# Norms, routing rows and rank sums rearranged in an adaLN block with linear attention and routed experts

### Which function is being tuned?

```python
# x [2, 2048, 256]; c [2, 256]; 16 heads of 16; 32 experts of width 128, top 4
mod = (_silu(c) @ wmod).reshape(2, 6, 1, -1)
sa, ca, ga, sb, cb, gb = (mod[:, i] for i in range(6))
ga = (2 * (ga >= 0) - 1) * jnp.maximum(jnp.abs(ga), 0.25)      # gb likewise
h = _layernorm(x) * (1 + ca) + sa
# causal linear attention of h:
#   q, k, v = split(h @ w.T);  k_exp = exp(k * scale) + 1e-6;  k_norm = cumsum(k_exp over time)
#   qs = softmax(q * scale per head) / k_norm
#   carry += k_exp (outer) v;  y_t = qs_t . carry_t;  out = y @ w_out
x = x + ga * attention(h)
h = _layernorm(x) * (1 + cb) + sb
# routed experts of h:
#   scores = softmax(h @ Wg);  weights, indices = top_k(scores, 4)
#   expert e takes its first C = 4 * P // 32 pairs in order of tokens:
#     out = silu(h @ W1[e]) * (h @ W3[e]) @ W2[e], times the pair's weight, added to its token
#   z = silu(h @ Ws1) * (h @ Ws3) @ Ws2   (shared expert, every token)
x = x + gb * (y + z)
```

### What does the change do?

The first norm (statistics, power and n1) gets a stage of its own, ta, one step ahead of t0, so the pipeline has seven stages. n1 moves on VectorE from in front of the reciprocal of k_norm to behind qT. The second norm is made on VectorE as rows, with shift and scale as rows of the modulation (`h2_mid`, then `h2`); ScalarE only copies the transposed tile out of PSUM, and copies the row from `h2` in place of a transpose back on TensorE. One VectorE reduction adds the four choice matrices into `taken`, and each rank sum takes one product with it in place of four. The rows of the modulation are made by matmuls of 512 columns, and the column form of the second norm's modulation is gone.

```diff
-STAGES = 6
+STAGES = 7
...
-    loop(3, TB // 2, 0)
-    for step in range(TB, TB + 6):
+    loop(4, TB // 2, 0)
+    for step in range(TB, TB + 8):
...
# GpSimd
-                if t0:
-                    ge_all(gp, (s["ln1_var_d"], t0.n + 1), (s["n1_d"], t0.n))
+                if ta:
+                    ge_all(gp, (s["ln1_var_d"], ta.n + 1), (s["n1_d"], ta.n))
                     gp.tensor_tensor(ln1_rstd[:, :], ln1_var[:, :], minus_half[:, :], ALU.pow).then_inc(s["ln1_rstd_d"], 1)
...
# TensorE
-                for h, chunk in ((0, 2), (1, 5)):
-                    for j in range(KD):
-                        mm = pe.matmul(ps[:, A_BANK + 2 * b + h, 0:D], c_wide[:, j, b, :],
-                                       wmod_sb[:, j, chunk * D:(chunk + 1) * D], start=(j == 0), stop=(j == KD - 1))
+                for h in range(2):
+                    for j in range(KD):
+                        mm = pe.matmul(ps[:, A_BANK + 2 * b + h, :], c_wide[:, j, b, :],
+                                       wmod_sb[:, j, 512 * (h + 1):512 * (h + 2)], start=(j == 0), stop=(j == KD - 1))
...
-            for i in range(2):
-                for o in range(KD):
-                    for j in range(KD):
-                        at = (3 + i) * D + P * o
-                        mm = pe.matmul(ps[:, S_BANK, 4 * i + 2 * o:4 * i + 2 * o + 2], wmod_sb[:, j, at:at + P], c_silu[:, j, :],
-                                       start=(j == 0), stop=(j == KD - 1))
-            mm.then_inc(s["modcol2_mm"], 1)
...
             def to_rank(t5, weights):
-                for k in range(TOPK):
-                    mm = pe.matmul(ps[:, S_BANK, D:D + E], weights[:, :], chosen[:, t5.p, k, :], start=False, stop=True,
-                                   skip_group_check=True)
-                return mm
+                return pe.matmul(ps[:, S_BANK, D:D + E], weights[:, :], taken[:, t5.p, :], start=False, stop=True,
+                                 skip_group_check=True)
...
-                if t4:
-
-                    if t2:
-                        ge(pe, s["att_raw"], 2 * t2.n + 1)
-                    for j in range(KD):
-                        mm = pe.transpose(ps[:, A_BANK, j * P:(j + 1) * P], h2T[:, t4.p, j, :], ident[:, :])
-                    mm.then_inc(s["rowT_mm"], 1)
                 if t5:
-                    ge(pe, s["chosen_d"], t5.n + 1)
+                    ge(pe, s["taken_d"], t5.n + 1)
                     to_rank(t5, before_bf).then_inc(s["rank_mm"], 1)
...
-                    ge(pe, s["n2_d"], t3.n + 1)
-                    for j in range(KD):
-                        mm = pe.transpose(ps[:, KV_BANK, j * P:(j + 1) * P], n2[:, j * P:(j + 1) * P], ident[:, :])
-                    mm.then_inc(s["n2T_mm"], 1)
+                    ge(pe, s["h2_d"], t3.n + 1)
+                    for j in range(KD):
+                        mm = pe.transpose(ps[:, KV_BANK, j * P:(j + 1) * P], h2[:, j * P:(j + 1) * P], ident[:, :])
+                    mm.then_inc(s["h2T_mm"], 1)
...
# ScalarE
-                    for j in range(KD):
-                        i = act.activation(h2T[:, t4.p, j, :], ps[:, KV_BANK, j * P:(j + 1) * P], ACT.Identity,
-                                           bias=modcol2[:, 0, j, t4.b:t4.b + 1], scale=modcol2[:, 1, j, t4.b:t4.b + 1])
-                    i.then_inc(s["h2T_d"], 1)
+                    act.copy(h2T[:, t4.p, :, :].rearrange("p j t -> p (j t)"), ps[:, KV_BANK, 0:D]).then_inc(s["h2T_d"], 1)
...
-                    act.copy(row[:, t4.p, 0:D], ps[:, A_BANK, 0:D]).then_inc(s["row_d"], 1)
+                    act.copy(row[:, t4.p, 0:D], h2[:, :]).then_inc(s["row_d"], 1)
...
-                if t3:
-                    ge(act, s["ln2_shift_d"], t3.n + 1)
-                    ge(act, s["n2T_mm"], t3.n)
-                    act.activation(n2[:, :], x_of(t3.n), ACT.Identity, bias=ln2_shift[:, :], scale=ln2_rstd[:, :])\
-                        .then_inc(s["n2_d"], 1)
...
# VectorE: once, at the start
+            dve.tensor_copy(modrow[:, :, 1, :], mod_rows[:, :, 1, :])
+            dve.tensor_scalar(modrow[:, :, 2, :], mod_rows[:, :, 2, :], 1.0, None, ALU.add).then_inc(s["modrow_done"], 1)
...
# VectorE: in each step (bn_stats, bn_aggr and ln1_var of the first norm go from t0 to ta where they stand)
-                if t0:
-                    ge(dve, s["ln1_rstd_d"], t0.n + 1)
-                    ge(dve, s["nT_d"], t0.n)
-                    dve.tensor_scalar(n1[:, :], x_of(t0.n), ln1_mv[:, 0:1], ln1_rstd[:, :], ALU.subtract, ALU.mult)\
-                        .then_inc(s["n1_d"], 1)
...
+                    dve.scalar_tensor_tensor(out=h2_mid[:, :], in0=x_of(t3.n), scalar=ln2_mv[:, 0:1], in1=modrow[:, t3.b, 2, :],
+                                             op0=ALU.subtract, op1=ALU.mult).then_inc(s["h2_mid_d"], 1)
...
                 if t3:
                     ge(dve, s["ln2_rstd_d"], t3.n + 1)
-                    ge(dve, s["n2_d"], t3.n)
-                    dve.scalar_tensor_tensor(out=ln2_shift[:, :], in0=ln2_mv[:, 0:1], scalar=-1.0, in1=ln2_rstd[:, :],
-                                             op0=ALU.mult, op1=ALU.mult).then_inc(s["ln2_shift_d"], 1)
+                    ge(dve, s["h2T_mm"], t3.n)
+                    ge(dve, s["row_d"], t3.n)
+                    ge(dve, s["h2_mid_d"], t3.n + 1)
+                    dve.scalar_tensor_tensor(out=h2[:, :], in0=h2_mid[:, :], scalar=ln2_rstd[:, :], in1=modrow[:, t3.b, 1, :],
+                                             op0=ALU.mult, op1=ALU.add).then_inc(s["h2_d"], 1)
...
+                if ta:
+                    ge(dve, s["ln1_rstd_d"], ta.n + 1)
+                    ge(dve, s["nT_d"], ta.n)
+                    dve.tensor_scalar(n1[:, :], x_of(ta.n), ln1_mv[:, 0:1], ln1_rstd[:, :], ALU.subtract, ALU.mult)\
+                        .then_inc(s["n1_d"], 1)
                 if t4:
                     ge(dve, s["idx_d"], t4.n + 1)
                     ge(dve, s["rest_mm"], t4.n - 1)
                     dve.tensor_tensor(chosen[:, t4.p, :, :], expert_no[:, :, :],
                                       row[:, t4.p, EXPERT:EXPERT + TOPK].unsqueeze(2).to_broadcast([P, TOPK, E]),
                                       ALU.is_equal).then_inc(s["chosen_d"], 1)
+                    ge(dve, s["chosen_d"], t4.n + 1)
+                    with nc.allow_low_precision(reason="zero or one"):
+                        dve.tensor_reduce(taken[:, t4.p, :], chosen[:, t4.p, :, :].rearrange("p k e -> p e k"), AX.X, ALU.add)\
+                            .then_inc(s["taken_d"], 1)
```

More of the change, by code:

```diff
@@ L119, in fixed @@
         body(*[fixed_tile(step - s) for s in range(STAGES)])
-    for step in range(0, 6):
+    for step in range(0, 8):
         fixed(step)
@@ L129, in loop @@
                 body(*[looped_tile(step, pair, s, batch) for s in range(STAGES)])
-    loop(3, TB // 2, 0)
-    for step in range(TB, TB + 6):
+    loop(4, TB // 2, 0)
+    for step in range(TB, TB + 8):
         fixed(step)
-    loop(TB // 2 + 3, NT // 2, 1)
+    loop(TB // 2 + 4, NT // 2, 1)
     for step in range(NT, NT + STAGES - 1):
@@ L205, in adaln_kernel @@
         ws2_gated = sb("ws2_gated", [P, B, KD, D])
-        modrow = sb("modrow", [P, B, 2, D])
+        modrow = sb("modrow", [P, B, 4, D])
         modcol = sb("modcol", [P, 2, KD, B])
-        modcol2 = sb("modcol2", [P, 2, KD, B])
         ident = sb("ident", [P, P])
@@ L232, in adaln_kernel @@
         wmod_sb = view(KD, 6 * D)
-        g_size = view(B * 2, D)
+        g_size = view(B, 2, D)
         phase(7424)
@@ L239, in adaln_kernel @@
         qm = view(KD, 2, P); qT = view(2, KD, P); kT = view(2, KD, P)
-        att = view(PAIRS, KD, 2, P); yT = view(KD, P); h2T = view(2, KD, P); n2 = view(D)
+        att = view(PAIRS, KD, 2, P); yT = view(KD, P); h2T = view(2, KD, P); h2 = view(D); h2_mid = view(D)
         phase(6400)
@@ L249, in adaln_kernel @@
         ln2_stats = sb("ln2_stats", [P, 6]); ln2_mv = sb("ln2_mv", [P, 2]); ln2_var = sb("ln2_var", [P, 1])
-        ln2_rstd = sb("ln2_rstd", [P, 1]); ln2_shift = sb("ln2_shift", [P, 1])
+        ln2_rstd = sb("ln2_rstd", [P, 1])
         row = sb("row", [P, 2, ROW])
@@ L254, in adaln_kernel @@
         e_top = sb("e_top", [P, TOPK]); chosen = sb("chosen", [P, 2, TOPK, E], BF16)
+        taken = sb("taken", [P, 2, E], BF16)
         slot_of = sb("slot_of", [P, TOPK, E]); slot = sb("slot", [P, TOPK]); kept = sb("kept", [P, TOPK])
@@ L306, in adaln_kernel @@
             att_mm att_raw y_mm y_out ds_mm state_d proj_mm x1_d
-            ln2_stats_d ln2_mv_d ln2_var_d ln2_rstd_d ln2_shift_d n2_d n2T_mm h2T_d logit_mm logits_d rowT_mm row_d
-            top_d top_at_d top_neg_d e_all_d e_top_d idx_d chosen_d rank_mm rest_mm slot_of_d slot_d kept_d
-            e_rec_d weight_d slot_i_d modcol2_mm modcol2_d sums_clear
+            ln2_stats_d ln2_mv_d ln2_var_d ln2_rstd_d h2_mid_d h2_d h2T_mm h2T_d logit_mm logits_d row_d
```

(73 more changed lines are left out.)

### What does the profiler show before the change?

One profiled execution on the slowest core, in us unless ns is written; L12 is line 12 of the kernel. 1 busy time (PEld: TensorE's weight loads), 2 busy tenths in 40 slices (PEclk: granted clock), 3 DMA queues, 4 the chain that ended last, 5 costly groups with the idle time before them and its releaser, 6 DMA issues.

```text
span 781.6 us, 19900 instructions
## 1 busy us (share of the span) xinstructions
PE 691.1 (88%) x4772; PEld 518.4 (66%) x4773; DVE 491.1 (63%) x2297; ACT 448.9 (57%) x1140; POOL 387.5 (50%) x468
## 2 busy tenths in 40 slices
PE   5689999999899999998395999999999999979990
PEld 5357666666566666666244788888888788845550
DVE  2467777787577877775243565656565566528774
ACT  1258777877578777776221666666666666630100
POOL 2001455544555444444462566666566566547666
PEclk9589999999899999999597999999999999998996
DMA  9994221111121111113146555555555455439984
GB/s 293 308 303 155 72 72 70 64 58 67 59 73 65 59 63 63 70 70 125 71 155 183 157 158 152 154 157 156 160 157 160 145 159 158 131 110 324 318 290 143
DMA packets 73829, 111.54 MB, mean 143 GB/s; under 512 B 11447, under 2 KB 56380, under 8 KB 73793
## 3 DMA queue, kind: packets, MB, share of 16 engines
q1 hardware_dynamic: 57088, 72.15, 30.7%
q0 software_dynamic: 14592, 36.87, 13.0%
q10 hardware_dynamic: 2112, 2.10, 0.8%
HBM read 63.47 MB, written 51.78 MB: 147 GB/s over the span
## 4 chain that ended last, share of the span: by engine, by line
PE 42%; DMA 4%; issue 4%; SPq 2%; POOL 2%; DVE 1%; ACT 1%; POOLq 0%; DVEq 0%; ACTq 0%
PE ps L785 17%; PE ps L807 8%; PE ps L657 6%; PE ps L800 4%; PE ps L667 2%; PE ps L794 2%; DMA pair_rows<-work,dest 1%; DMA w<-pair_rows 1%; DMA slots<-row,slot_i 1%; SPq L364 1%; POOL slots L528 1%; POOL w L559 1%; DMA slots<-no_row 1%; SPq L356 0%; DMA work<-slots 0%
## 5 line engine op out<-in xcount | busy, mean ns | idle before, releaser
L551 POOL DMA_INDIRECT pair_rows<-work,dest x160 | 156.7, 979 | 122.5 <-issue 95.0
L785 PE MATMUL ps<-w,work 128*128 x640 | 166.3, 383 | 0.8 <-ACT work L929 0.3
L528 POOL DMA_INDIRECT slots<-row,slot_i x128 | 125.4, 979 | 61.9 <-issue 56.5
L785 PEld LDWEIGHTS ps<-w,work 128*128 128x128 f32 x640 | 122.0, 192 | 19.3 <-issue 2.9
L807 PE MATMUL ps<-w2e,work 128*128 x320 | 95.9, 382 | 0.9 <-DVE work L1227 0.7
L1227 DVE COPY work<-ps 128x128 f32<-128x128 f32 x160 | 46.9, 293 | 77.7 <-PE ps L794 76.0
L936 ACT ACTIVATE work<-ps,wt 128x256 f32<-128x256 f32 x160 | 75.7, 473 | 15.0 <-PE ps L807 2.7
L926 ACT ACTIVATE work<-ps 128x128 f32<-128x128 f32 x160 | 44.3, 277 | 64.1 <-PE ps L785 64.1
L524 POOL TENSOR_TENSOR ln_rstd<-ln_var,minus_half 128x1 f32<-128x1 f32 x32 | 17.6, 550 | 114.0 <-issue 75.2
L929 ACT COPY work<-ps 128x256 f32<-128x256 f32 x160 | 59.5, 372 | 25.0 <-PE ps L800 16.2
L832 ACT ACTIVATE work<-ps 128x1024 f32<-128x1024 f32 x64 | 65.4, 1023 | 12.7 <-PE ps L626 12.7
(11 more groups left out here) (178 smaller groups left out, 1420.3 us busy)
## 6 DMA issues: line engine op xcount, KB each, us to landing
work<-slots SPq DMA_DIRECT2D x160, 136.0 KB
w<-pair_rows SPq DMA_DIRECT2D x32, 512.0 KB, 4.7
w2e<-in_L_ffn_W_dram SPq DMA_DIRECT2D x1, 4096.0 KB, 23.8
h2T_dram<-work SPq DMA_DIRECT2D x32, 128.0 KB, 1.8
out_dram<-w SPq DMA_DIRECT2D x32, 128.0 KB, 3.7
x_all<-in_L_attn_x_dram SPq DMA_DIRECT2D x3, 1280.0 KB, 12.9
pair_rows<-work,dest POOLq DMA_INDIRECT x160
slots<-no_row SPq DMA_DIRECT2D x17, 136.0 KB, 3.1
```

What stands on the lines that cost most here:

```text
L528: gp.indirect_dma_start(slots, bass.IndirectOffsetOnAxis(ap=slot_i[:, t5.p, k:k + 1], axis=0), row[:, t5.p, :], None).then_inc(scattered[t ...
L551: gp.indirect_dma_start(pair_rows, bass.IndirectOffsetOnAxis(ap=dest[:, q, :], axis=0), yb[:, q % 4, :], None, bounds_check=N * TOPK - 1, ...
L785: mm = pe.matmul(ps[:, 2 + q % 2, 0:2 * HE], xbT[:, q, j, :], w13[:, ds(e, 1), j, :].rearrange("p o n -> p (o n)"), start=(j == 0), stop=( ...
```

### How fast was the old version?

| | |
|---|---|
| median of three runs | 780.78 us (780.52 to 782.4) |
| the profiled execution's own time | 783.19 us, span 781.6 us |
| busy over the span | TensorE 691.1, VectorE 491.1, ScalarE 448.9, GpSimd 387.5 us |
| busy in the 100 us from 150 us | TensorE 91.85, VectorE 73.82, ScalarE 73.81, GpSimd 49.35 us |
| granted clock in that stretch | 0.97 of full speed |
| row transposes of one step (L708) | 0.38 us in all |
| the four rank products of one step (L647, before_bf) | 0.25 us in all, and as many again with rest_bf |

### What happened to the run time?

The edit saved 3.9% of the run time.

The changed kernel takes 750.44 us (median of three runs, 749.9 to 752.86) against 780.78 us: 0.9614 of the time before, 95% interval 0.9576 to 0.9652, or 30.3 us less. The profiled executions have spans of 747.9 and 781.6 us. The range of 750 to 772 us held the time at its very lower end, 10.6 us under the 761 us forecast. The kernel before was profiled in an execution of 783.19 us, 2.4 us above its median, the changed one in an execution of 749.9 us, 0.5 us under its own; so the spans lie 3.4 us further apart than the medians.

The account below looks back on a forecast made before the run. A circle through GpSimd was taken to bound the loop's 10.3 us steps; steps of 9.5 us, about 0.85 less over some 26, save 22 us, less 2 to 3 us for the start: 761 us, range 750 to 772.

Parts of the forecast that it names:

- a circle through GpSimd: Attention and routing loop: second norm's power, four scatters, first norm's power, n1 and back set the 10.3 us step.
- The way from n1 back to the second power: Same loop: n1, its transposes, hT and projection, x1 and its statistics, then the next power after 3.70 us idle GpSimd.
- The next limit: Loop after the change: scores, logits, hT, keys and values, k_exp, values on ScalarE with TensorE close in 9.4 us.
- the 0.87 us wait in front of hT: ScalarE's wait for n1's transposes in the kernel before, taken off 10.26 us to give the 9.4 us step.
- a margin for VectorE: Loop: VectorE's own chain, estimated 9.3 us, is nearly as long as 9.4 us, so steps of 9.5 us were expected.
- TensorE's removed work: Loop: row transposes (0.38 us) and six of eight rank products (about 0.4 us) go, mostly in shadow, bringing little.
- The start: Before the steady steps: one more pipeline step, matmuls twice as wide and VectorE passes over PSUM cost 2 to 3 us.
- The change of batch: Two steps between the halves of the tiles; the prediction gave them no term of their own.
- The way to the other side: Loop: VectorE's extra work lengthens the path to q_soft and x1; steps 10.4 us, about 784 us; slower had chance 0.03.

### Why was the prediction right, and where it was off?

**The main cause: the first norm left a circle through GpSimd. Right, but one part of the path was another than predicted.** Before, each step of 10.38 us ran as one chain: the second norm's power and four scatters on GpSimd, the first norm's power behind them, then n1 (the first norm of the tile) on VectorE, and what VectorE does behind n1 until the next second power can start. GpSimd stood idle for 3.70 to 3.77 us in front of that power in every steady step, and VectorE waited 1.44 us and more for the first norm's power in front of n1. Moving the first norm a step ahead and nothing else gave 749.68 us, against 782.63 us for the kernel before beside it, and the whole change 750.44 against 780.78 us; everything but that move gave 794.8 us, 1.0165 of the time before. A further power of 0.57 us behind the scatters lengthened each step of the kernel before by 0.52 us, and each step of the changed kernel by at most 0.01 us. GpSimd, busy for half of the span, set the time together with VectorE, since it works in order and the first norm's power stood behind scatters that it did not need.

**The way from n1 back to the second power. Misread, by a narrow margin.** The prediction led it over n1's transposes, hT (n1 transposed, shifted and scaled) and the projection to the residual x1. The rows of the kernel before show another path:

```profile
244.08 1.75 DVE L1028 RECIPROCAL work<-k_norm 128x256 f32<-128x256 f32 x1
...
244.56 1.03 PE L700 MATMUL ps<-wo,work 128*128 128x256 f32 x4
...
245.74 0.36 DVE L1031 TENSOR_TENSOR x_all<-x_all,ps 128x256 f32<-128x256 f32 x1
```

The residual (L1031) starts without an idle mark, straight behind the reciprocal of k_norm, 1.75 us long, which stood behind n1 on VectorE. The projection (L700) had ended at 245.59 us, 0.15 us earlier, so the way over n1's transposes and the projection was nearly as long; hT, which feeds only the queries, keys and values, was on neither. So the idle 3.70 us of GpSimd were VectorE's own work in its order, from n1 over this reciprocal and the residual to the statistics. The change put n1 behind that row of work too, so the reciprocal no longer waits for GpSimd. How much of the gain comes from n1 a step ahead and how much from its new place on VectorE stays open, as no run separated them.

**The next limit: ScalarE with TensorE at 9.4 us, plus 0.1 us. Right in kind, but it is nearly TensorE alone.** The forecast took the 0.87 us wait in front of hT off the step and added a margin for VectorE, for steps of 9.5 us. Measured were steady steps of 9.40 us. In the changed kernel the chain of work that ended last runs over TensorE group by group, and its groups wait for ScalarE in only two places, 0.17 us for hT and 0.07 us for k_exp: some 9.14 us of the 9.40 us are TensorE's own work. With the first norm ahead alone the step was 9.52 us, and there TensorE had no wait left at all. The margin for VectorE was not needed. The forecast put VectorE's chain at 9.3 us, which its own terms do not give: 10.26 us less VectorE's three waits (1.44, 0.65 and 0.17 us), plus 0.96 us of added work, is 9.0 us. VectorE was busy for 57.00 of 60 us, 8.9 us a step, and still waited up to 0.40 us for the projection.

**TensorE's removed work lies mostly in the shadow of hT and k_exp. Right, though priced too high.** The two row transposes were put at 0.38 us and the six rank products at about 0.4 us. Those are busy times, which overlap; in the chain of work that ended last, transposes take 0.22 us and the products that went 0.14 us. With the first norm ahead alone the step was 9.52 us, in the whole change 9.40 us, so of these 0.36 us only about 0.1 us came off the step. The row transposes put back alone cost 0.03 us a step, although TensorE shows 59.88 busy of 60 us; the rank products were not tried alone. The Trainium skill warns of this reading (Perfetto Trace Analysis, introduction): for how close a kernel is to roofline, matmul busy time is "a bad metric, because matmuls are pipelined". The trace agrees with it in so far as more work went in beside a busy share of nearly one. But the room was small, 0.17 us in front of the keys and values; the 0.22 us of transposes already filled it.

**The start: 2 to 3 us longer. The step that missed, in sign.** The wide rows of the modulation do lengthen it: the first keys and values matmul begins at 27.53 us, not at 22.57 us, which is 5.0 us and more than I allowed (with the first norm ahead and the narrow rows it began at 23.18 us). But the first steps, in which the pipeline fills, are shorter as well. From the first keys and values matmul to the second it was 10.9 us and is 9.4 us, as n1 of the next tile is ready and no longer waits for statistics behind q_off. Part of the rest is the clock: in the kernel before it was 0.66 of full speed from 45 to 50 us, and the third keys and values group took 2.89 us; in the changed kernel it was full there, and that group took 1.98 us. From the first of these groups to the first second-norm power it was 35.3 us and is 29.1 us. By that power the changed kernel leads by 1.3 us, about 4 us away from the forecast. The first norm alone reached that power at 52.60 us, so the wider start costs 4.0 us, which the shorter steps of the full change just pay back.

**The change of batch: left out of the sum. The largest miss.** GpSimd's 2.76 us of multiplications for the shared expert's weights stood on the same chain and made TensorE idle for 3.37 us. In this pause, at about 200 us, its granted clock fell from full speed to 0.50, the lower level of 1.2 GHz, and it stayed there for the 5 us from 201 to 206 us: the keys and values group took 3.46 us and not 1.96 us. Two steps were 14.04 and 11.37 us long, 25.41 us together. With the first norm ahead the clock stayed full, and the two steps with the same marks take 18.15 us, 7.3 us less; the two steps around these multiplications, one mark earlier there, take 18.72 us, so the multiplications cost nothing. Moving them alone to the start of the kernel before gained 4.4 us. These lengths are from one execution each, and the low level did not cost the same everywhere: with everything but the first norm's move, steady steps of 10.78 us, the two steps were 13.82 and 10.72 us.

The spans differ by 33.7 us, where some 19.5 us were forecast (22 us in 26 steps, less 2 to 3 us). The steps themselves were sized nearly right: 26 of them saved 23.2 us, 0.89 us each and not 0.98 us, as some steps of the kernel before were shorter than 10.38 us. That is 1.2 us over the forecast, the start 3.8 us, the change of batch 7.3 us, and the last steps and what follows them 1.9 us, which adds up to the 14.2 us. The medians differ by 30.3 us, less than the spans, as the profiled execution of the kernel before was 2.4 us slower than its median. About half of the miss comes from the change of batch, a stretch that the sum did not hold.

**The way to the other side, VectorE's extra work on a circle. Real, but not with this change, and by another way.** The prediction feared a longer way back to q_soft and the residual. With the first norm back in its step, the added work on the second norm lengthened every step by 0.40 us, and the kernel took 794.8 us; but it did so on GpSimd's circle, as the second norm's power took 0.74 and not 0.55 us and the scatters behind it started later. With the circle open the same work did not lengthen the step: the whole change has steps of 9.40 us, the first norm ahead alone 9.52 us, and VectorE's wait in front of the residual shrank from up to 0.83 to up to 0.40 us.

### What carries over to other kernels?

When an engine's idle time in front of one instruction is the same in every step, it may stand on a circle: follow what passes through it, and count all that stands in order on each engine of that circle, also work that it does not need; busy shares don't show it. The steady idle time is a hint and no proof. The changed kernel's GpSimd also idles a steady 2.34 to 2.38 us in its later steps, and one more power there costs nothing. Then take an instruction out of the circle by making it a step earlier, before taking work off any engine. The test is cheap: one small instruction more at the suspected place cost 0.52 of its 0.57 us in each step where it stood on the circle, and nothing where it did not. Look at singular steps too, since work that is done once can stand on the same circle and bring a pause in which TensorE's clock falls, as it did here.

### What did the runs show of the hardware that I had not expected?

A power of 128 numbers on GpSimd takes 0.55 us in the kernel before and 0.69 to 0.74 us where VectorE's `h2_mid`, with two SBUF inputs of 128x256, begins 0.17 to 0.21 us ahead of it; with the first norm ahead alone, where there is no h2_mid, it takes 0.55 us. The Trainium skill (SBUF — State Buffer, Who interferes with whom) says that a VectorE instruction with two SBUF inputs contends with a GpSimd instruction that reads SBUF, and calls the shared pair of ports an exclusive lock. The trace agrees in direction; waiting until h2_mid ends (about 0.3 us) would be more than the 0.14 to 0.19 us seen. No run here moved one of the two instructions away from the other, so the cause is not shown.

The two VectorE operations that make the second norm take 0.48 us each, where the 128x256 operation that makes n1 takes 0.41 us, and the reduction of the choice matrices takes 0.37 us. So the work added to VectorE is about 0.2 us a step more (1.33 us against 1.12 us of lengths added up) than the forecast had put down. VectorE's busy time grew less, by about 0.85 us a step (46.64 us in 60 us at 10.38 us a step, then 57.00 us in 60 us at 9.40 us a step), as neighbouring instructions overlap.
